# A graph layer with layer norm on one core: the first stage, over eight chunks of x, is issued in another order

### Which function is being tuned?

```python
def layer(x, adj, W, b):                 # x 4096x256, adj 4096x4096, W 256x256, all float32
    h = maximum(layernorm(x, eps=1e-5), 0)
    rowsum = adj.sum(axis=1)
    d = where(rowsum > 0, rowsum ** -0.5, 0)
    support = (d[:, None] * adj * d[None, :]) @ h
    return x + relu(support @ W + b)
```

### Which lines change?

The first chunk is centred, turned, copied out and projected in halves, the second half being turned into the other `moved` buffer. For chunks 1 to 3 the turning stands inside the projection of the chunk before (after 3, 2 and 1 of its tiles). The row sums stand later in ScalarE's list. There are 20 useless turnings at the start, not 32. W is loaded ahead of chunk 1. On VectorE `rest_of_raw(5)` stands ahead of `subtract(0, ...)`, and on GpSimd `mean_of(5)` ahead of `scale_of(0)`.

```diff
@@ -36,7 +36,7 @@
 EARLY = 6
 HELD = 2
 
-WARM = 32
+WARM = 20
 
 
 def panel_order(k):
@@ -209,6 +209,8 @@
         mean_ready = sem("mean_ready")
         rstd_ready = sem("rstd_ready")
         h_ready = sem("h_ready")
+        half_turned = sem("half_turned")
+        half_hT_ready = sem("half_hT_ready")
         h_turned = sem("h_turned")
         hT_ready = sem("hT_ready")
         hW_done = sem("hW_done")
@@ -289,8 +291,8 @@
             half = BW // 2
             sp.dma_start(h(0)[:, 0:half, :], x[0][:, 0:half, :]).then_inc(x_first, DMA)
             sp.dma_start(h(0)[:, half:BW, :], x[0][:, half:BW, :]).then_inc(x_landed[0], DMA)
+            sp.dma_start(w_sb[:, :, :], w.rearrange("(f p) n -> p f n", p=P)).then_inc(w_landed, DMA)
             load_x(1)
-            sp.dma_start(w_sb[:, :, :], w.rearrange("(f p) n -> p f n", p=P)).then_inc(w_landed, DMA)
             for c in range(2, NC):
                 load_x(c)
                 if c < 7:
@@ -355,6 +357,17 @@
                 at_least(act, hW_done, c - 1)
                 nc.scalar.copy(hT(c), pair_of(("turn", c))[:, :, :]).then_inc(hT_ready, 1)
 
+            def take_first_half():
+                act.wait_ge(half_turned, 1)
+                columns = slice(0, PW // 2)
+                nc.scalar.copy(hT(0)[:, :, columns],
+                               pair_of(("turn", 0))[:, :, columns]).then_inc(half_hT_ready, 1)
+
+            def take_second_half():
+                act.wait_ge(h_turned, 1)
+                columns = slice(PW // 2, PW)
+                nc.scalar.copy(hT(0)[:, :, columns], moved[1][:, :, columns]).then_inc(hT_ready, 1)
+
             def round_raw(c):
 
                 act.wait_ge(hW_done, c + 1)
@@ -372,15 +385,19 @@
                 nc.scalar.activation(total(pos)[:, f, :], total(pos)[:, f, :], ACT.Relu,
                                      bias=b_sb[:, f:f + 1]).then_inc(rectified, 1)
 
-            take_turned(0)
-            sum_nat(0)
+            take_first_half()
+            take_second_half()
             take_turned(1)
             for c in range(6):
                 round_raw(c)
+
+                if c < 2:
+                    sum_nat(c)
                 take_turned(c + 2)
-                if c < EARLY - 1:
-                    sum_nat(c + 1)
+                if 2 <= c < EARLY - 1:
+                    sum_nat(c)
             round_slot(0)
+            sum_nat(EARLY - 1)
             round_raw(6)
             round_slot(1)
             take_product(7)
@@ -464,8 +481,8 @@
             mean_of(3)
             rstd_of(0)
             mean_of(4)
+            mean_of(5)
             scale_of(0)
-            mean_of(5)
             rstd_of(1)
             mean_of(6)
             scale_of(1)
@@ -477,16 +494,16 @@
 
         @block.vector
         def _(dve):
-            def take_stats(c):
-                for t in range(BW):
+            def take_stats(c, tiles=range(BW)):
+                for t in tiles:
                     if c == 0 and t == 0:
                         dve.wait_ge(x_first, DMA)
                     if t == (BW // 2 if c == 0 else 0):
                         dve.wait_ge(x_landed[c], DMA)
                     nc.vector.bn_stats(stats[:, c * BW + t, :], h(c)[:, t, :]).then_inc(stats_made, 1)
 
-            def centre(c):
-                for t in range(BW):
+            def centre(c, tiles=range(BW)):
+                for t in tiles:
                     j = BW * c + t
                     if c == 0 and t == 0:
                         dve.wait_ge(mean_first, 1)
@@ -571,8 +588,9 @@
                 nc.vector.tensor_tensor(out=x_out(pos)[:, f, :], in0=total(pos)[:, f, :], in1=x_out(pos)[:, f, :],
                                         op=ALU.add).then_inc(out_ready, 1)
 
-            take_stats(0)
-            centre(0)
+            for half in (range(BW // 2), range(BW // 2, BW)):
+                take_stats(0, half)
+                centre(0, half)
             take_stats(1)
             centre(1)
             take_stats(2)
@@ -582,9 +600,9 @@
                 take_stats(c)
                 rest_of_raw(c - 3)
                 centre(c)
+            rest_of_raw(5)
             for c in range(2):
                 subtract(0, c)
-            rest_of_raw(5)
             for c in range(2):
                 subtract(1, c)
             for g, (k, q, panels) in enumerate(SLOTS):
@@ -617,29 +635,34 @@
                     signal, count = uses[key][1]
                     pe.wait_ge(signal, count)
 
-            def turn(c):
+            def turn(c, tiles=range(BW)):
                 key = ("turn", c)
                 pair_free(key)
-                for t in range(BW):
+
+                into = moved[1] if (c, tiles[0]) == (0, BW // 2) else pair_of(key)
+                for t in tiles:
                     pe.wait_ge(h_ready, BW * c + t + 1)
                     for f in range(FD):
-                        mm = nc.tensor.transpose(pair_of(key)[:, f, t * P:(t + 1) * P],
+                        mm = nc.tensor.transpose(into[:, f, t * P:(t + 1) * P],
                                                  h(c)[:, t, f * P:(f + 1) * P], ident[:, :])
-                mm.then_inc(h_turned, 1)
-
-            def project(c):
+                mm.then_inc(h_turned if tiles[-1] == BW - 1 else half_turned, 1)
+
+            def project(c, tiles=range(BW)):
                 half = BW // 2
-
-                at_least(pe, raw_ready, c - 1)
-                pe.wait_ge(hT_ready, c + 1)
-                for a in range(2):
-                    for t in range(half):
-                        tile = half * a + t
-                        for f in range(FD):
-                            mm = nc.tensor.matmul(chunk_product(c)[:, a, t * D:(t + 1) * D],
-                                                  hT(c)[:, f, tile * P:(tile + 1) * P], w_sb[:, f, :],
-                                                  start=(f == 0), stop=(f == FD - 1))
-                mm.then_inc(hW_done, 1)
+                if tiles[0] == 0:
+
+                    at_least(pe, raw_ready, c - 1)
+                for tile in tiles:
+                    if c == 0 and tile == 0:
+                        pe.wait_ge(half_hT_ready, 1)
+                    if tile == (half if c == 0 else 0):
+                        pe.wait_ge(hT_ready, c + 1)
+                    own = chunk_product(c)[:, tile // half, tile % half * D:(tile % half + 1) * D]
+                    for f in range(FD):
+                        mm = nc.tensor.matmul(own, hT(c)[:, f, tile * P:(tile + 1) * P], w_sb[:, f, :],
+                                              start=(f == 0), stop=(f == FD - 1))
+                if tiles[-1] == BW - 1:
+                    mm.then_inc(hW_done, 1)
 
             def multiply(k, pos, i, g, p):
                 if i < HELD:
@@ -681,14 +704,16 @@
             pe.wait_ge(consts_made, 1)
             for _ in range(WARM):
                 nc.tensor.transpose(moved[1][:, 0, 0:P], ident[:, :], ident[:, :])
-            turn(0)
+            turn(0, range(BW // 2))
+            turn(0, range(BW // 2, BW))
             pe.wait_ge(w_landed, DMA)
-            project(0)
-            turn(1)
-            for c in range(1, NC):
-                if c + 1 < NC:
-                    turn(c + 1)
-                project(c)
+
+            for c, n in enumerate((3, 2, 1, 0, 0, 0, 0)):
+                if n:
+                    project(c, range(n))
+                turn(c + 1)
+                project(c, range(n, BW))
+            project(NC - 1)
             for g, (k, q, panels) in enumerate(SLOTS):
                 for p, i in enumerate(panels):
                     pos = q * len(panels) + p
```

### What does the profiler show before the change?

How to read it: one execution, slowest core, us unless ns; L and a number is a source line. 1 busy time by engine, 2 the same in 40 slices (tenths; PEclk the granted TensorE clock), 3 DMA queues, 4 the chain that set the end, 5 groups by cost and what they waited for, 6 DMA issues and landing times.

```text
span 401.8 us, 5151 instructions
## 1 busy us (share of the span) xinstructions
PE 391.6 (97%) x1760; PEld 326.1 (81%) x1760; DVE 311.3 (77%) x314; ACT 286.3 (71%) x281; POOL 112.1 (28%) x273
## 2 busy tenths in 40 slices
PE   7999799999999999999999999999999999999995
PEld 6888588888888888888888888888888888878884
DVE  4785589486977969686868697796968697899996
ACT  2789597877777787777797778778797778345532
POOL 2363247545321213232322333221342223000000
PEclk9999899999999999999999999999999999999999
DMA  8999989989999999999999999999999997789566
GB/s 280 423 415 418 422 352 386 423 356 386 387 384 380 380 398 357 420 347 387 427 419 421 409 423 413 409 385 409 426 420 395 404 382 271 313 315 361 160 183 237
DMA packets 23049, 149.50 MB, mean 372 GB/s; under 512 B 2801, under 2 KB 3057, under 8 KB 6385
## 3 DMA queue, kind: packets, MB, share of 16 engines
q1 hardware_dynamic: 23024, 149.19, 93.6%
HBM read 144.97 MB, written 4.21 MB: 371 GB/s over the span
## 4 chain that ended last, share of the span: by engine, by line
PE 96%; DVE 1%; ACT 1%; issue 0%; POOL 0%; POOLq 0%; ACTq 0%
PE moved L673 22%; PE moved L674 22%; PE moved L675 22%; PE held L674 7%; PE held L673 7%; PE held L675 7%; PE held L639 7%; PE moved L683 2%; PE moved L626 1%; ACT turned L356 1%; DVE lo L524 1%; DVE G L501 0%; ACT hi L350 0%; ACT acc L372 0%; DVE acc L558 0%
## 5 line engine op out<-in xcount | busy, mean ns | idle before, releaser
L350 ACT ACTIVATE hi<-at,s 128x1024 fp32r<-128x1024 f32 x112 | 122.9, 1145 | 62.4 <-issue 62.3
L543 DVE TENSOR_TENSOR acc<-moved,acc 128x1024 f32<-128x1024 f32 x84 | 102.8, 1224 | 62.9 <-PE moved L675 62.7
L673 PE MATMUL moved<-hi,G 128*128 128x512 f32 x384 | 149.7, 390 | 0.0
L674 PE MATMUL moved<-lo,G 128*128 128x512 f32 x384 | 149.4, 389 | 0.0
L675 PE MATMUL moved<-hi,G 128*128 128x512 f32 x384 | 149.4, 389 | 0.0
L524 DVE SCALAR_TENSOR_TENSOR lo<-at,s,hi 128x1024 fp32r<-128x1024 f32 x112 | 140.8, 1278 | 5.9 <-ACT hi L350 5.9
L337 ACT ACTIVATE nat<-nat 128x2048 f32<-128x2048 f32 x64 | 121.7, 1902 | 2.3 <-DMA nat<-in_adj 2.3
L673 PEld LDWEIGHTS moved<-hi,G 128*128 128x128 f32 x384 | 72.1, 188 | 15.4 <-DVE acc L543 0.4
L675 PEld LDWEIGHTS moved<-hi,G 128*128 128x128 f32 x384 | 72.1, 188 | 15.0
L674 PEld LDWEIGHTS moved<-lo,G 128*128 128x128 f32 x384 | 72.1, 188 | 14.8
L449 POOL TENSOR_TENSOR row_sum<-part 128x1 f32<-128x1 f32 x32 | 23.1, 722 | 192.7 <-ACT nat L337 192.6
(11 more groups left out here) (47 smaller groups left out, 202.2 us busy)
## 6 DMA issues: line engine op xcount, KB each, us to landing
nat<-in_adj SPq DMA_DIRECT2D x64, 1024.0 KB, 10.1
at<-in_adj_t SPq DMA_DIRECT2D x64, 1024.0 KB, 7.7
acc<-in_x SPq DMA_DIRECT2D x5, 512.0 KB, 9.3
nat<-d_dram SPq DMA_DIRECT2D x2, 1024.0 KB, 5.5
nat<-in_x_t SPq DMA_DIRECT2D x4, 512.0 KB, 4.2
turned<-in_x_t SPq DMA_DIRECT2D x4, 512.0 KB, 5.5
out<-nat SPq DMA_DIRECT2D x4, 512.0 KB, 5.1
out<-turned SPq DMA_DIRECT2D x3, 512.0 KB, 5.1
```

The lines of the kernel that those rows point to most:

```text
L350: nc.scalar.activation(hi[g % RING][:, 2 * c:2 * c + 2, :], at[g % LA][:, 2 * c:2 * c + 2, :], ACT.Copy, scale=s[:, j:j + 1]).then_inc(hi_ ...
L543: nc.vector.tensor_tensor(out=own, in0=pair[:, :, :], in1=own, op=ALU.add).then_inc(taken, 1)
L673: nc.tensor.matmul(into[:, f, :], big, hi[g % RING][:, t, :], start=begins, stop=False)
L674: nc.tensor.matmul(into[:, f, :], big, lo[g % RING][:, t, :], start=False, stop=False)
```

### What were the times without the change?

| what | value |
|---|---|
| time, median of 3 runs | 403.92 us |
| profiled execution: its own time, its span | 403.87 us, 401.8 us |
| PE busy | 391.6 us, 97% |
| DVE, ACT, POOL busy | 311.3, 286.3, 112.1 us |
| chain that ended last, by engine | PE 96%, DVE 1%, ACT 1% |
| DMA | 149.50 MB, mean 372 GB/s |
| PE busy from 48 to 398 us | 349.07 us of 350 |

### What was predicted before the run?

TensorE, busy 349.07 of 350 us from the second stage's first matmul, sets the end, so first-stage savings come off almost whole: 4.2 + 2.0 + 1.1 - 1.0 = 6.3 us, from 403.9 to about 397.7 us, range 396.3 to 400.6.

### Did it help?

New time over old: 0.9843, so faster.

| kernel | time, median | runs | ratio to the kernel before, 95% interval |
|---|---|---|---|
| before | 404.06 us | 6 (402.96 to 404.33, and one disturbed run of 443.28, which is left out of the ratio; without it the median is 404.01) | |
| changed | 397.38 us | 6 (397.26 to 397.60) | 0.9843 [0.9821, 0.9865] |

A forecast was written before the change was run, and what follows sets the result against it.

The forecast's parts named there:

- The pause and the clock behind it: TensorE before the last first-stage projection: with the low part ahead, 2.39 us pause and half clock go, 4.2 us.
- The start of the first projection: Start of the first stage: first projection begins near 7.7 us, not 9.76, a gain of about 2 us.
- turning within the projection gives 1.1 us: Chunk 1, first stage: turning within the projection hides the copy, for which TensorE stood 1.1 us.
- the later chunk 1 costs 1.0: First stage: chunk 1 comes about 0.6 us later from VectorE, costing part of the gain; 1.0 us subtracted in the sum.
- The row sums: Later row sums cost nothing, as the loads queued before them keep the DMA busy beyond 27 us.
- The way to a slower kernel: First stage: clock at half for some 16 us, adding 8 us or more, ending near 405.5 us; chance of slower 0.03.

### Why the prediction of 397.7 us was right, and which of its steps was not

The main cause of the measured 6.7 us is one reordering on VectorE: the low part of chunk 5's product (`rest_of_raw(5)`, what the rounding leaves), for which TensorE's last projection waits, is made ahead of two subtractions. Done alone on the kernel before it takes 4.2 us (403.40 to 399.23 us, on one chip). The rest comes from the start of the first stage: 2.1 us between the two traces, and 2.5 us by the medians, which were taken on different chips.

**The pause and the clock behind it.** The prediction said that TensorE's 2.39 us ahead of the last projection go, and with them 1.8 us of half clock (1.2 GHz of 2.4), 4.2 us in all. The reordering alone gave 4.2 us, and the last two projections ran without a pause as one row of 7.07 us. The parts were measured apart: with the pause filled by 24 useless turnings the kernel before became 1.7 us faster, which is the clock alone; with the low part put back into the changed kernel, an execution whose clock held took 399.86 us, 2.5 us more than the changed kernel, which is the pause alone. The Trainium skill (TensorE: Matmul & The Clock Gate, What's actually happening) tells that half rate is the default state and that activity releases it. The start of these traces agrees, where the useless turnings go from 7 to 12 in a microsecond, and the turnings in the pause kept the clock at 1.00. What the prediction did not say is that the same pause does not always bring the fall: with the low part put back, the traced clock held behind 2.38 us, and three of six runs were 1.9 us slower, with mean granted clocks of 0.993 to 0.996 against 0.997 to 1.000. That those three are runs in which it fell is inferred. The same section says that the monitor's window runs freely and does not start with the kernel. The two levels would fit that; the cause of the difference between runs was not isolated.

**The start of the first projection.** Said: 9.76 us becomes about 7.7, a gain of about 2 us. Measured: 7.75 us. Two things carry it. The second half of chunk 0 is turned from 7.21 us, as VectorE finishes it, and no longer behind 32 useless turnings, of which the last ended at 7.70 us; and the pause of 1.19 us for the copying out is gone, since the first half is copied out (6.55 to 7.13 us) while TensorE waits for the second. With 32 turnings again, the changed kernel took 398.72 us, 1.3 us more. The halves were not put back alone; from the same run, where the first projection came 1.20 us behind the last useless turning against 2.06 us in the kernel before, they are worth an estimated 0.9 us. W's place was not tried alone either. Loaded ahead of chunk 1 it landed at 5.6 us, before at 7.8 us, which would have been just about the start of the first projection.

**The step that missed: turning within the projection gives 1.1 us, the later chunk 1 costs 1.0.** The prediction held that TensorE stood 1.1 us for the copy of chunk 1, which is how long the chain of waits stays on ScalarE there. The timeline of the kernel before shows that it did not:

```profile
13.29 1.91 PE L626 MATMUL moved<-ident,acc 128*128 128x128 f32 x16
...
14.37 1.01 ACT L356 COPY turned<-moved 128x1024 f32<-128x1024 f32 x1 [0.74 <-PE moved L626]
...
15.43 3.72 PE L639 MATMUL held<-w_sb,turned 128*128 128x256 f32 x16 [0.23 <-ACT turned L356]
```

Sixteen matmuls, the turnings of chunks 1 and 2, stand in a row, and the second eight ran while ScalarE copied. TensorE was idle for 0.23 us. The chain follows the copy and leaves out that other work. The cost was wrong too: VectorE's statistics of chunk 1 began at 7.33 us after the change and 7.16 before, 0.17 us later and not 0.6, since VectorE had waited 0.35 us for chunk 1's data anyway and now does not; nothing in the prediction accounts for the rest of its 1.0. With the turnings put back outside the projections, the changed kernel took 397.99 us, 0.6 us more; TensorE then waited 0.87 us for VectorE's chunk 2, where the changed kernel waits 0.24 us. So the interleaving has a worth, but a smaller one and for another reason than said: TensorE is 2 us earlier than before, VectorE's chunk 2 is not (centred from 12.61 us, before from 12.44), and the two tiles projected ahead of its turning fill that wait. The real cost lies there too: without the interleaving, the 2.0 us gained at the first projection shrank to 1.5 at the start of the second stage (5.8 us ahead of the kernel before, less the 4.3 of the reordering). The two terms stood for 0.1 us together in the sum and 0.06 us was measured, so that the total held is here the luck of two wrong sizes that cancel.

**The row sums.** Said: their later place costs nothing. That holds: the second stage, from its first matmul to the end, is 353.6 us in both traces. What the prediction left out is that the place is needed. With the sums back at their old places in the changed kernel, an execution took 398.72 us and its second stage started 1.35 us later, because the first piece of the adjacency lands at 10.88 us and its sum then stands ahead of chunk 1's copy. In the kernel before that copy was wanted only at 14.3 us, behind the sum's end at 13.6. An earlier start made a harmless order harmful.

**The sum.** 2.4 + 1.8 + 2.0 + 1.1 - 1.0 = 6.3 us was forecast. The traces have, from one start of the second stage to the other, 6.41 us: 4.3 at its end and 2.1 at the start of the first stage (24.35 to 22.28 us in the chain of waits, for the start of chunk 3's projection). The way to a slower kernel, a clock that stays at half through chunks 1 to 3, did not come: twelve matmuls of the first projection took 2.76 us, where sixteen take 3.62 at full clock, and the longest pause left behind the useless turnings is 0.69 us.

### What carries over to other kernels?

On an engine that keeps a list of its own, look at what stands ahead of the operation that the bottleneck engine waits for, and whether its input was long ready: moving one such operation gave two thirds of this gain. Count the clock with a pause of TensorE, and be ready for it to fall in some executions only; times on two levels may be a sign of it. A stop in the chain of waits is not idle time: read the idle figure of the engine's own row before giving it a price. And when one engine gets its work earlier, look again at every operation that used to be harmless in front of the next step.

### What did the runs show of the hardware?

- **One pause, two outcomes.** Behind 2.38 us of pause the granted clock was 1.00 in a traced execution of one kernel; behind 2.39 us it was 0.50 in the kernel before. By the granted clock the fall did not come in the pause there, but when TensorE had been working again for most of a microsecond; the last projection starts at 43.18 us. The columns are PE, PEld, DVE, ACT, POOL, granted clock, DMA share and GB/s:

```profile
42.00:43.00 1.00, 0.00 (x0) 0.00 (x0) 1.00 (x1) 1.00 (x2) 0.92 (x2) 1.00 1.02 426
43.00:44.00 1.00, 0.82 (x4) 0.74 (x5) 1.00 (x2) 0.93 (x1) 0.16 (x1) 1.00 0.99 410
44.00:45.00 1.00, 1.00 (x4) 0.82 (x3) 1.00 (x2) 0.00 (x0) 0.00 (x0) 0.50 1.06 442
```

  None of the 25 runs of the kernel before is below 402.63 us, where it took about 401.7 with its pause filled, and the 19 of them in the experiments have mean granted clocks of 0.992 to 0.996 (0.996 to 0.999 with the pause filled). So there it seems to have fallen each time.
- **The start varies, and useless work copies the variation into the time.** The same 32 turnings ended between 6.91 and 8.28 us in four traces. The kernel before scattered over 1.4 us in five runs (402.96 to 404.33, the one of 443.28 left out), the changed one over 0.34 us, and the one with 20 turnings and the turnings outside the projections over 0.12 us. With 20 the last ends at 6.08 us in the changed kernel's trace, ahead of the second half of chunk 0, which it would hold up.
- **The granted clock of the profile does not show the rise at the start.** It is 1.00 in every stretch from 1.6 to 8.6 us, while the matmuls of 128 columns that fall into a microsecond go from 7 to 12 in the kernel before. The 20 useless turnings of the changed kernel took 0.21 us each (1.67 to 5.92 us), the 24 in the filled pause 0.11 us each (39.84 to 42.46 us), so at the start the engine ran at half rate under a figure of 1.00.
